# Two gathering stages of a vision kernel: where each chunk's norm and feed-forward stand among the slots of the next

## The diff under test

In l2f GpSimd's program is ordered anew: each root stands behind the first gathered slot of a chunk instead of the third, and the roots of chunks 0 and 1 follow each other. VectorE makes the statistics at the start of a chunk as before, but rescales and splits after the first two slots of the combination. The turns, the logits and the softmax's shift come one slot later. In l3g all engines' programs are written without loops; the norm and the feed-forward of a chunk stand between the slots of the next one, the statistics behind the weighing and reduction of its first slot, and the root between the gathers of its first and second slot. TensorE's turned rows now have one PSUM tile, the feed-forward another.

```diff
@@ -939,14 +939,10 @@
                 gather = sampling.gather
                 gather.open(pool)
                 gather.pool(pool, range(0, AHEAD * CH + 1))
-                for c in range(NORM_AHEAD):
-                    root(c)
-                gather.pool(pool, range(AHEAD * CH + 1, AHEAD * CH + NBUF - 1))
-                for i in range(sampled_chunks - 1):
-                    root(i + 1)
-                    gather.pool(pool, range((i + AHEAD) * CH + NBUF - 1, (i + AHEAD + 1) * CH + NBUF - 1))
-                root(sampled_chunks)
-                gather.pool(pool, range((NCH - 1) * CH + NBUF - 1, S))
+                root(0)
+                for i in range(1, sampled_chunks + 1):
+                    root(i)
+                    gather.pool(pool, range((i + AHEAD - 1) * CH + 1, min((i + AHEAD) * CH + 1, S)))
             else:
                 for c in range(NORM_AHEAD):
                     root(c)
@@ -1048,6 +1044,11 @@
                 after = dict(zip((0, 1, 2, 3, 5, 6), steps))
                 next_steps = points.vector(dve, i - 1) if points and i else ()
                 next_after = dict(zip((1, 4, 7), next_steps))
+                if sampling and not last_chunk:
+                    *stats, rescale, split_again = norm_steps(i + NORM_AHEAD, False)
+                    for step in stats:
+                        step()
+                    after = {0: rescale, 1: split_again}
                 for k in range(CH):
                     if sample:
@@ -1059,7 +1060,7 @@
                     weigh(k)
                     dve.wait_ge(s["y_read"], i * CH + k + 3)
                     last = dve.tensor_reduce(mixed[:, k], scaled[:, k % 2].rearrange("p e c -> p c e"), AX, ALU.add)
-                    if k == 6 and not last_chunk:
+                    if k == (7 if sampling else 6) and not last_chunk:
                         shift(i + 1)
                     if k in after:
                         after[k]()
@@ -1117,9 +1118,7 @@
                 if following and i:
                     dve.wait_ge(s["added"], 2 * i)
                     following.norm.centre(dve, i - 1)
-                if sampling and not last_chunk:
-                    norm(i + NORM_AHEAD, False)
-                elif following:
+                if following and last_chunk:
                     follow(i - 1)
                 combine(i, sample, last_chunk)
                 if not last_chunk:
@@ -1195,9 +1194,10 @@
                     mm = pe.matmul(ps_y[k % 2][:, e], hidden[:, e, k * P:(k + 1) * P], w2[:, e], start=False, stop=(e == E_N - 1))
                 mm.then_inc(s["y"], 1)
-            TURN_LATE = 2 if NT_BUF == 1 else 1
+            TURN_AT, TURN_LATE = (2, 3) if sampling else (1, 1)
             HIDDEN_AT = (range(0, 2), range(2, 4), range(4, 6), range(6, 8)) if points else (range(0, 3), range(3, 6), range(6, 8), ())
-            LOGITS_AT = {3: range(0, 2), 4: range(2, 4), 5: range(4, 6), 6: range(6, 8)}
+            LOGITS_AT = {4: range(0, 2), 5: range(2, 5), 6: range(5, 8)} if sampling else \
+                {3: range(0, 2), 4: range(2, 4), 5: range(4, 6), 6: range(6, 8)}
             def chunk(i, sample, last_chunk=False):
@@ -1216,7 +1216,7 @@
                             points.project(pe, 2 * (i - 2) + k // 3)
                     if last_chunk:
                         continue
-                    if k == 1:
+                    if k == TURN_AT:
                         pe.wait_ge(s["logits_read"], i + 1)
                         turn(i + 1, 0)
                     if k == TURN_LATE:
@@ -1274,7 +1274,7 @@
                     gelu(i, 1, e)
                     if points and i >= 2 and e == E_N // 2 - 2:
                         points.copy_turned(act, m)
-                    if e == E_N // 2 - 1:
+                    if e == (E_N if sampling else E_N // 2) - 1:
                         act.wait_ge(s["turned"], (i + 1) * 2 + 1)
                         turned(0)
...
-            g.pool(pool, range(0, NBUF - 1))
             pool.wait_ge(s["const"], 1)
-            for i in range(NCH - 1):
-                g.pool(pool, range(i * CH + NBUF - 1, (i + 1) * CH + NBUF - 1))
-                root(i)
-            g.pool(pool, range((NCH - 1) * CH + NBUF - 1, S))
+            g.pool(pool, range(0, CH + 1))
+            for c in range(NCH - 1):
+                root(c)
+                g.pool(pool, range((c + 1) * CH + 1, min((c + 2) * CH + 1, S)))
             root(NCH - 1)
...
+            for at in range(S):
+                i, k = divmod(at, CH)
+                v = g.sampled[at % 2][:].rearrange("p k c -> p (k c)")
+                pe.wait_ge(g.read, at + 1 + NBUF)
+                if at:
+                    pe.wait_ge(s["copied"], at)
+                for m in range(NPAIR):
+                    cols = slice(m * P, min((m + 1) * P, K2 * C))
+                    mm = pe.transpose(ps_t[0:cols.stop - cols.start, m * P:(m + 1) * P], v[:, cols], ident[:])
+                mm.then_inc(s["turned"], 1)
+                pe.wait_ge(s["copied"], at + 1)
+                if at >= 2:
+                    pe.wait_ge(s["added"], at - 1)
+                if i and k == 4:
+                    pe.wait_ge(s["w_read"], i)
+                for m in range(NPAIR):
+                    rows = slice(0, min(P, K2 * C - m * P))
+                    mm = pe.matmul(ps_o[at % 2][:, 0:C], vt[at % 2][rows, m], taps_w[rows, m], start=(m == 0), stop=(m == NPAIR - 1))
+                mm.then_inc(s["made"], 1)
+                if i and k == 2:
+                    tokens(i - 1)
+                if i and k == 3:
+                    logits(i - 1, at)
+                    up(i - 1, (0, 1))
+                if i and k == 4:
+                    up(i - 1, (2, 3))
+                if i and k >= 5:
+                    down(i - 1, range(3 * (k - 5), min(3 * (k - 4), CH)))
+            tokens(NCH - 1)
+            logits(NCH - 1, S)
+            up(NCH - 1, range(UNITS))
+            down(NCH - 1, range(CH))
...
+            for at in range(S):
+                i, k = divmod(at, CH)
+                if k == CH - 1 and i + 1 < NCH:
                     g.stage(act, i + 1)
+                act.wait_ge(s["turned"], at + 1)
+                if at >= 2:
+                    act.wait_ge(s["made"], at - 1)
+                act.activation(vt[at % 2][0:last, NPAIR - 1], ps_t[0:last, (NPAIR - 1) * P:NPAIR * P], ACT.Copy)
+                act.activation(vt[at % 2][:, 0:NPAIR - 1].rearrange("p m n -> p (m n)"), ps_t[:, 0:(NPAIR - 1) * P], ACT.Copy)\
+                   .then_inc(s["copied"], 1)
+                if i and k == 2:
+                    tokens(i - 1)
+                if i and k == 3:
+                    gelu(i - 1, (0, 1))
+                if i and k == 4:
+                    gelu(i - 1, (2, 3))
+            tokens(NCH - 1)
+            gelu(NCH - 1, range(UNITS))
...
-                dve.wait_ge(s["added"], (c + 1) * CH + 2)
-                link(dve.tensor_scalar(square[:], x, 1.0, None, ALU.mult))
-                link(dve.tensor_reduce(total[:], square[:], AX, ALU.add))
+                x, n = X[:, c * CH:(c + 1) * CH], xn[:, c * CH:(c + 1) * CH]
+                dve.wait_ge(s["added"], (c + 1) * CH)
+                link(dve.tensor_reduce(total[:], x, AX, ALU.add))
                 link(dve.tensor_scalar(total[:], total[:], -1.0 / C, None, ALU.mult))
-                link(dve.tensor_tensor(n, square[:], over(total), ALU.add))
+                link(dve.tensor_tensor(n, x, over(total), ALU.add))
                 link(dve.tensor_tensor(square[:], n, n, ALU.mult))
                 link(dve.tensor_reduce(var[:], square[:], AX, ALU.add))
                 link(dve.tensor_scalar(var[:], var[:], 1.0 / C, 1e-5, ALU.mult, ALU.add))
                 dve.sem_inc(s["var"], 1)
+            def rescale(c):
+                link = chain(dve, s["dve"], c * NORM_STEPS + 6)
+                n = xn[:, c * CH:(c + 1) * CH]
                 dve.wait_ge(s["rstd"], c + 1)
                 link(dve.tensor_tensor(n, n, over(rstd), ALU.mult))
-                dve.wait_ge(s["tokens"], c + 1)
+                if c:
+                    dve.wait_ge(s["tokens"], c)
                 link(high_part(dve, parts[:, :, 0], n))
                 dve.tensor_tensor(parts[:, :, 1], n, parts[:, :, 0], ALU.subtract).then_inc(s["parts"], 1)
-                assert link.count[0] == NORM_STEPS
-            with dve.Fori(0, NCH) as i:
-                def add(k):
-                    at = i * CH + k
-                    xs = X[:, bass.ds(at, 1)].rearrange("p s c -> p (s c)")
-                    dve.wait_ge(s["made"], at + 3)
-                    dve.tensor_tensor(xs, xs, ps_o[k % 2][:, 0:C], ALU.add).then_inc(s["added"], 1)
-                for k in range(CH):
-                    r, n = divmod(k, NBUF)
-                    dve.wait_ge(s["copied"], i * CH + k + 1)
-                    g.vector(dve, i * ROUNDS + r, n, k, i)
-                    if k == 0:
-                        store_w(i)
```

(123 more changed lines are left out.)

## The program it belongs to

```python
# layer 2: mixer (depthwise, points gathered bilinearly), then a mixture of 8 experts
xp  = einsum('bchw,oc->bohw', x, pw_w)
off = einsum('bchw,oc->bohw', xp, off_w) + off_b     # 9 points x 2 offsets
x  += einsum('bckhw,ck->bchw', bilinear_gather(xp, y(off), x(off)), dw_w)
t   = layer_norm(tokens(x))                          # over 64 channels
p   = softmax(t @ gate_w + gate_b);  cw = p where p is among its top 2, else 0
x  += sum_e cw[e] * (gelu(t @ W1[e] + b1[e]) @ W2[e] + b2[e])
# layer 3: mixer (deformable convolution), then a feed-forward of selected tokens
x  += einsum('bgckhw,ogck->bohw', mask * bilinear_gather(ln_c(x)), w_dcn) + b_dcn
t   = layer_norm(tokens(x))
weights = t @ wr + br                                # the larger half's tokens are selected
y   = (gelu(t @ w1 + b1) @ w2 + b2) * weights        # on the selected tokens, else 0
x  += t + y
```

## The kernel as it stood

| what | value |
|---|---|
| time, median of 3 runs | 3822.52 us (3817.81 to 3823.14) |
| profiled execution: its own time, and its span | 3821.71 us, 3819.8 us |
| busy: TensorE, VectorE, ScalarE, GpSimd | 64%, 61%, 21%, 44% |
| mean granted TensorE clock of the profiled execution | 0.756 of full speed |
| first and last gather of l3g issued at | 2830.6 us, 3666.8 us |

### One profiled run, no edit

One profiled execution on the slowest core, in us unless ns is written; L12 is line 12 of the kernel. 1 busy time (PEld: TensorE's weight loads), 2 busy tenths in 40 slices (PEclk: granted clock), 3 DMA queues, 4 the chain that ended last, 5 costly groups with the idle time before them and its releaser, 6 DMA issues. The chain is left out here.

```text
span 3819.8 us, 35587 instructions
## 1 busy us (share of the span) xinstructions
PE 2427.2 (64%) x13568; PEld 1869.6 (49%) x13568; DVE 2332.8 (61%) x2895; ACT 809.5 (21%) x1347; POOL 1692.2 (44%) x1499
## 2 busy tenths in 40 slices
PE   2868996980666889925566666686922455444541
PEld 2757995980233579912344444465312344334441
DVE  5982887120799678844466666673054666666656
ACT  1241553002233145400111111112100111111110
POOL 2000002000788511127777777741027777777730
PEclk7986998995889989957788888886965555555555
DMA  1000000005000011123333343331013333333321
GB/s 28 1 1 10 1 1 11 1 10 62 8 0 0 1 37 34 42 73 105 94 100 108 108 118 108 108 87 28 0 54 105 100 102 102 102 102 101 102 57 25
DMA packets 129052, 213.77 MB, mean 56 GB/s; under 512 B 47102, under 2 KB 83350, under 8 KB 128135
## 3 DMA queue, kind: packets, MB, share of 16 engines
q0 software_dynamic: 62208, 169.95, 15.4%
q1 hardware_dynamic: 66695, 41.81, 5.1%
HBM read 184.97 MB, written 26.69 MB: 55 GB/s over the span
## 5 line engine op out<-in xcount | busy, mean ns | idle before, releaser
L1918 POOL DMA_INDIRECT l3g_rows<-l_table,l_index x648 | 627.4, 968 | 196.8 <-issue 195.3
L1918 POOL DMA_INDIRECT l2f_rows<-l_table,l_index x648 | 624.9, 964 | 201.2 <-issue 192.5
L1968 PE MATMUL l2f_ps_sampled<-l2f_rows,ident 128*128 128x512 f32 (+1 forms) x1152 | 378.5, 486 | 218.2 <-DVE l2f_rows L1936 152.1
L1648 POOL TENSOR_TENSOR l1w_point<-l1w_hat_x,l1w_hat_a 128x1296 f32<-128x1296 f32 x100 | 291.6, 2952 | 350.7 <-ACT l1w_hat_x L1609 233.9
L1968 PEld LDWEIGHTS l2f_ps_sampled<-l2f_rows,ident 128*128 128x128 f32 x1152 | 199.9, 209 | 396.8 <-DVE l2f_rows L1936 224.6
L1693 PE MATMUL l1w_ps_acc<-l1w_part,ident 128*128 128x384 f32 x600 | 230.2, 527 | 206.6 <-DVE l1w_part L1668 206.6
L1942 DVE TENSOR_REDUCE l3g_sampled<-l3g_rows 128x576 f32<-128x2304 f32 x72 | 293.3, 4074 | 2.5
L1693 PEld LDWEIGHTS l1w_ps_acc<-l1w_part,ident 128*128 128x128 f32 x600 | 113.2, 201 | 323.5 <-DVE l1w_part L1668 234.8
L1936 DVE TENSOR_TENSOR l2f_rows<-l2f_rows,l2f_ps_near_weight 128x2304 f32<-128x2304 f32 x72 | 183.4, 2547 | 108.5 <-DMA l2f_rows<-l_table,l_index 108.5
L2215 PE MATMUL l3g_ps_turn<-ident,l3g_sampled 128*128 128x128 f32 (+1 forms) x360 | 93.0, 422 | 225.8 <-DVE l3g_sampled L1942 225.8
L2223 PE MATMUL l3g_ps_out<-l_taps_w,l3g_sampled_t 128*128 128x64 f32 (+1 forms) x720 | 182.2, 424 | 61.2 <-ACT l3g_sampled_t L2261 61.2
(11 more groups left out here) (533 smaller groups left out, 5142.7 us busy)
## 6 DMA issues: line engine op xcount, KB each, us to landing
l2f_rows<-l_table,l_index POOLq DMA_INDIRECT x648, 2.8
l3g_rows<-l_table,l_index POOLq DMA_INDIRECT x648
l_table<-l2x_xp SPq DMA_DIRECT2D x24, 320.0 KB
l_table<-late_xn SPq DMA_DIRECT2D x24, 320.0 KB
l1w_v_halo<-v_image SPq DMA_DIRECT2D x16, 320.0 KB
l_table<-l1f_next_zeros SPq DMA_DIRECT2D x4, 648.0 KB
load_x_channels<-in_x SPq DMA_DIRECT2D x4, 576.0 KB
v_image<-l1a_v SPq DMA_DIRECT2D x16, 144.0 KB
```

Of the source, the lines that this page charges most:

```text
L1648: pool.tensor_tensor(point[n % 2][:], hat_x[e][:], hat_a[(q * N + d) % 2][:], ALU.mult).then_inc(s["point"], 1)
L1918: pool.indirect_dma_start(out=self.rows[s % NBUF][:, k], out_offset=None, in_=self.table, in_offset=bass.IndirectOffsetOnAxis(ap=self.inde ...
L1968: mm = pe.matmul(out, self.ident[:], self.gather.rows[n][:, points, q * C:(q + 1) * C], start=(q == 0), stop=(q == CORNERS - 1))
```

## Timing with the edit

Run time went up by 4.5%.

The kernel takes 3991.95 us (median of 4 runs, 3988.39 to 3994.12) against 3822.07 us (4 runs): 1.0446 times as long, 95% interval 1.0428 to 1.0464, or 170 us more. 4009 us were forecast. The profiled execution took 3994.12 us, its span is 3992.2 us.

A forecast was written before the change was run, and what follows sets the result against it. GpSimd's issuing of gathers was taken to bound the kernel where the change acts. Stalls of 99 us (last stage), 72 and 20 us (depthwise stage), less 5 us in the tails, made 186 us on 3822.5: 4009 us, range 3970 to 4045.

The forecast's parts named there:

- What bounds the stages: Both gather stages: GpSimd issues 648 gathers one behind another, 824 and 826 us per stage, with nothing piling up behind them.
- The main cause: Roots of both stages: moved two slots earlier, before the statistics are there, so the wait passes from VectorE to GpSimd.
- The last stage: l3g: landing 2.4, weighing 2.5, reduction 4.1, statistics 3.4, together 12.4 us of stalled GpSimd, at eight chunks 99 us.
- The depthwise stage: l2f: GpSimd stalls about 12 us at six chunks, 72 us, plus some 20 us at the first of these roots.
- The gathers' own time: Both stages: gathers of 968 and 964 ns each plus about 0.30 us of issue, with no change to them forecast.
- The tails: Outside the gathers, which hide the other gains: VectorE's waits and the spread feed-forward gain perhaps 5 us.
- The strongest other way: Rival: VectorE's chain sets the pace, 18 us waits at 14 chunks go, about 3570 us; chance of faster 0.04.

## Afterwards

### Why the prediction was right in its mechanism, and where its sum was off

**What bounds the stages: right.** The forecast said that the issuing of 648 gathers on GpSimd bounds each of the two stages, one behind another with nothing piled up. Of the 172 us by which the profiled execution grew, 165 lie between the first and the last gather of the two stages, and they are gaps between gathers.

**The main cause: right, and shown.** The forecast said that moving each root (GpSimd's own step between gathers in a chunk's norm, for which VectorE makes the statistics) two slots earlier makes GpSimd, not VectorE, wait. That is what happened: GpSimd, which works its program in order, reached the roots before VectorE's statistics were there and issued no gathers meanwhile, and its waits for the statistics grew by 181 us inside the stretches of gathers. With GpSimd's order of roots put back and everything else of the change kept, the kernel took 3819.28 us against 3825.11 us of the kernel before; with that order alone put into the kernel before, it took 3937.12 us in one run. The order of the roots, together with the place of the statistics in the last stage, is the cause of the slowdown.

**The last stage (l3g), 12.4 us of stall at each of eight chunks, 99 us: right in its path, and close in part by luck.** 97.9 us were measured, 12.2 us at a root on average. At one of 12.0 us it was 1.8 us of landing, 2.6 of weighing, 4.1 of reduction, 0.2 of addition and 3.3 of statistics. The landing was sized at 2.4 us, which the rows before do not give: 2.8 us from issue less the 0.95 us of the gather itself is 1.85. The addition was left out, and the two misses cancel in part. With the statistics moved ahead of the weighing and reduction, the waits at these eight roots fell to 46.8 us.

**The depthwise stage (l2f), stalls of 72 us at six chunks and of 20 us at the root that follows directly on another: a little high.** 65.3 and 18.0 us were measured, 10.9 us at a chunk for the 12 forecast. The later shift of the logits was sized at 1.5 us; from the start of a chunk's last weighing to the end of its statistics it was 20.2 us for 19.4, so 0.8 us. GpSimd came to the root 9.4 us after that start, for some 9 forecast.

**The gathers' own time, taken as unchanged: missed.** In both stages together they became 12 us shorter, which gives back part of the stalls. A typical gather kept its 0.95 us; gathers over 1.2 us, all but one of them issued while VectorE worked on two SBUF operands, fell from 40 to 8.

**The tails, said to gain 5 us: missed.** They lost 6: 5.0 us between the two stages' gathers and 1.2 behind the last one. That the spread would shorten a tail did not show. The stretch between the two stages' gathers took 280 to 302 us in the profiled executions of six kernels, and went with the clock granted to TensorE, not with the spread: in three kernels with the very same VectorE, ScalarE and TensorE programs (the changed one, and those with its roots put back by one and by two slots) it took 295, 282 and 302 us at 0.76, 0.80 and 0.74 of full speed.

**The sum.** 99 + 72 + 20 - 5 = 186 us were forecast against 170 us: 10 us too much of stalls, 12 us of shorter gathers and 5 us of shorter waits for row buffers not seen, and 11 us too hopeful in the tails. So the misses, too, offset each other in part.

**The strongest other way**, that VectorE's chain sets the pace and its 18 us waits would be gained, did not happen: VectorE's waits for the root did go (148.0 us at nine roots of the last stage became 1.0 us, 111.2 us at nine of the depthwise one became 4.3), and nothing was gained, because they lay off the path. It was also priced a little high, as the 18 us held for the last stage alone: at the six chunks of the depthwise stage the wait was 15.0 to 16.3 us. With the stalls taken away, by putting the roots back by two slots or by one, the medians were 0.2% and 0.3% below the kernel before. The two stretches of gathers together were then 5.9 us shorter (two slots) and 3.5 us longer (one slot) than before, and the stretch between them, whose clock varies, 12 us longer and 8 us shorter. So it is not shown that the spread of norm and feed-forward gains anything.

### What to carry to other kernels

On an engine that bounds a stage, every instruction that waits for another engine must stand behind enough of its own work: here one slot of gathers (11.3 us) more ahead of each root covered the 12.2 us stalls of the last stage but for 1 us and the 10.9 us stalls of the depthwise one wholly, and a second slot covered the rest (but for the 7 us at the first root, which the kernel before had too). An idle wait on an engine off the path (VectorE's 18 us at each root of the last stage) can be the slack that keeps the bounding engine going; before removing it, ask where the wait goes. The Trainium skill, "PSUM — Partial Sum Buffer", "Engine vs sequencer instructions", calls GpSimd's queue strictly first in, first out. The trace agrees, as no gather passed the waiting root in any of the eight gaps of 12.0 to 13.3 us, though VectorE had already reduced the slot that held the next row buffer.

### What the runs showed of the hardware

A gather's time on GpSimd goes with what VectorE does beside it: the median was 0.95 us, but one issued 0.15 us after VectorE began a 0.69 us rescaling (`TENSOR_TENSOR` of two SBUF operands) took 1.44 us, and one issued 0.08 us after a 4.95 us addition of two SBUF operands began took 5.77 us. In both, the gather ended 0.9 us after VectorE's instruction. This coincidence held for 47 of the 48 gathers over 1.2 us in the two kernels; that VectorE is the cause was not tried by a run of its own.

The clock granted to TensorE between the two stages' gathers, a mean over both of its levels (1.2 and 2.4 GHz), was 0.74 to 0.81 of full speed in six profiled executions, and the stretch took 302, 295, 290, 282, 281 and 280 us in the order of 0.74, 0.76, 0.77, 0.80, 0.81 and 0.81. These 22 us are 0.6% of the kernel, more than the 0.2% and 0.3% that the totals with the roots put back differ from the kernel before.
